# Quantised feed-forward: the second norm's statistics moved from VectorE to ScalarE, and VectorE's steps reordered

**Profile.** One profiled execution on the slowest core, in us unless ns is written; L12 is line 12 of the kernel. 1 busy time (PEld: TensorE's weight loads), 2 busy tenths in 40 slices (PEclk: granted clock), 3 DMA queues, 4 the chain that ended last, 5 costly groups with the idle time before them and its releaser, 6 DMA issues. The chain is left out here.

```text
span 3494.5 us, 49675 instructions
## 1 busy us (share of the span) xinstructions
PE 2850.3 (82%) x18386; PEld 1568.1 (45%) x18386; DVE 2727.2 (78%) x4601; ACT 1948.8 (56%) x3313; POOL 2091.6 (60%) x1175
## 2 busy tenths in 40 slices
PE   7968888576599378999999999999999999658633
PEld 3458777443477223344443444444443444234412
DVE  4667766655211339999999999999999999967598
ACT  3434443543111057778877788778877788425244
POOL 0026565221300318899999999999999999922100
PEclk9968788687699679999999999999999999979856
DMA  1000000101233334444444454444544444420000
GB/s 57 0 2 4 4 4 4 28 1 34 105 129 129 55 114 149 162 151 176 154 151 164 147 178 153 154 154 157 174 156 149 160 151 155 152 71 1 23 6 19
DMA packets 121628, 344.02 MB, mean 98 GB/s; under 512 B 15739, under 2 KB 46610, under 8 KB 120626
## 3 DMA queue, kind: packets, MB, share of 16 engines
q1 hardware_dynamic: 115506, 332.31, 28.1%
q0 software_dynamic: 3072, 6.00, 1.0%
q10 hardware_dynamic: 2816, 2.62, 0.2%
HBM read 328.61 MB, written 14.68 MB: 98 GB/s over the span
## 5 line engine op out<-in xcount | busy, mean ns | idle before, releaser
L2133 POOL TENSOR_TENSOR mb_h<-mb_h,mb_BC 128x1024 f32<-128x1024 f32 x512 | 1217.9, 2401 | 165.5 <-DVE mb_h L2425 165.4
L2425 DVE TENSOR_TENSOR_SCAN mb_h<-mb_dA,mb_bx 128x512 f32<-128x512 f32 x1024 | 1193.9, 1212 | 18.6 <-ACT mb_dA L2288 18.6
L2521 PE MATMUL mb_y<-mb_h,ident 128*128 128x512 f32 x2048 | 950.2, 605 | 116.7 <-POOL mb_h L2133 116.5
L2288 ACT ACTIVATE mb_dA<-mb_delta,mb_A 128x511 f32<-128x511 f32 x1024 | 659.4, 712 | 180.7 <-DVE mb_h L2425 177.4
L2521 PEld LDWEIGHTS mb_y<-mb_h,ident 128*128 128x128 f32 x2048 | 373.8, 190 | 655.9 <-issue 393.7
L2421 DVE TENSOR_TENSOR mb_bx<-mb_du,mb_BC 128x512 f32<-128x512 f32 x1024 | 658.6, 696 | 1.9 <-ACT mb_du L2232 1.9
L250 PE MATMUL mb_p<-mb_xT,mb_in_w 128*128 128x512 f32 x512 | 239.4, 612 | 19.0 <-ACT mb_sz L2192 13.5
L250 PE MATMUL mb_p<-mb_upad,mb_convd 128*128 128x512 f32 x512 | 225.0, 592 | 0.8 <-ACT mb_upad L2180 0.8
L1837 DVE TENSOR_TENSOR me_h<-me_s,me_p 128x320 f32<-128x320 f32 x64 | 31.2, 488 | 221.8 <-ACT me_s L1814 221.8
L1791 POOL DMA_INDIRECT me_y<-expert_results,slot x32 | 31.1, 972 | 259.4 <-DMA expert_results<-me_oe 250.0
L763 POOL COPY rs_vs<-rw_v 128x256 f32<-128x256 f32 x16 | 8.4, 525 | 277.2 <-PEq L81 210.6
(11 more groups left out here) (452 smaller groups left out, 5480.5 us busy)
## 6 DMA issues: line engine op xcount, KB each, us to landing
mb_BC<-mamba_BC SPq DMA_DIRECT2D x256, 1024.0 KB, 5.2
me_W<-in_L_ffn_W SPq DMA_DIRECT2D x24, 1024.0 KB, 9.6
mb_in_w<-in_L_attn_in_proj_w SPq DMA_DIRECT2D x4, 1024.0 KB, 4.9
mb_convd<-in_mamba_taps SPq DMA_DIRECT2D x4, 1024.0 KB, 7.4
expert_rows<-me_zero SPq DMA_DIRECT2D x1, 2560.0 KB, 10.6
x<-in_x SPq DMA_DIRECT2D x4, 512.0 KB, 4.8
me_xe<-expert_rows SPq DMA_DIRECT2D x8, 256.0 KB, 10.7
expert_results<-me_oe ACTq DMA_DIRECT2D x8, 256.0 KB, 7.6
```

The lines of the kernel that those rows point to most:

```text
L2133: tt(hk, hk, buffer(k, it)[:, 1, :, :], ALU.mult).then_inc(*pos(f"hc_{k}{part}"))
L2288: i = av(dA[k % 2][:, c, s, 1:], delta[:, it % 2, mc, 1:], ACT.Exp, scale=A[:, MC * layer(it) + mc, n:n + 1])
L2425: nc.vector.tensor_tensor_scan(h[k % NBUF][:, c, s, :], dA[k % 2][:, c, s, :], bx[s][:, :], 0.0, ALU.mult, ALU.add).then_inc(*dvs(f"sc{s}_ ...
L2521: i = mm(ybank[c][:, :], m.ident[:, :], h[k % NBUF][:, c, s, :], start=False, stop=e == HALF - 1 and s == SU - 1)
```

**Starting point.**

| what | value |
|---|---|
| median time, three runs | 3489.33 us (3488.97 to 3490.24) |
| the profiled execution: its time, its span | 3498.05 us, 3494.5 us |
| busy over the whole span: PE, VectorE (DVE), ScalarE (ACT) | 2850.3, 2727.2, 1948.8 us |
| 3400 to 3430 us, a stretch of this stage: PE, DVE, ACT busy | 11.39, 29.04, 18.02 us |
| 3430 to 3460 us: PE, DVE, ACT busy | 12.94, 28.41, 19.13 us |

**Task.**

```python
def _L1_ffn_ref(x, ln1_g, ln1_b, w1, b1, ln2_g, ln2_b, w2, b2):
    def act_quant_fake(x):
        scale = 127.0 / clip(max(abs(x), axis=-1), 1e-05)
        return clip(round(x * scale), -128.0, 127.0) / scale
    # bitlinear: act_quant_fake(x) @ weight_quant_fake(w).T + b
    h = layernorm(x, ln1_g, ln1_b)
    h = bitlinear(h, w1, b1)                  # 256 -> 1024
    h = jax.nn.gelu(h, approximate=False)
    h = layernorm(h, ln2_g, ln2_b)            # the second norm, over 1024
    h = bitlinear(h, w2, b2)                  # 1024 -> 256
    return h
x = _layernorm(x + _L1_ffn_ref(...))          # the last norm
```

**Modification.** The gelu now also writes a row sum (`accum_out`). ScalarE turns it into the mean with a small copy, and a pass of squared deviations from the mean sums up the variance; each of the three steps waits for the one before, tile by tile. The square root takes the division and epsilon as its scale and bias. VectorE's `second_stats` is gone. ScalarE's `second_sqrt(b + 1)` stands ahead of `scaled(b)`, and VectorE's `first_products(b + 1)` ahead of `second_products(b - 1)`.

```diff
--- before.py
+++ after.py
@@ -2930,7 +2930,8 @@
         q1, q2 = ({n: sb(f"qf_{n}{k}", [P, TPB]) for n in ("max", "scale", "inv")} for k in (1, 2))
         inv2 = sb("qf_inv_2", [P, 2, TPB])
         lna, lnc = ln_buffers(sb, "qf_lna", TPB), ln_buffers(sb, "qf_lnc", TPB)
-        stats, mv, sd, rstd = (sb(f"qf_{n}", s) for n, s in (("stats", [P, TPB, 2, 6]), ("mv", [P, TPB, 2]), ("sd", [P, TPB]), ("rstd", [P, TPB])))
+        sums, mv, sd, rstd = (sb(f"qf_{n}", s) for n, s in (("sums", [P, TPB]), ("mv", [P, TPB, 2]), ("sd", [P, TPB]), ("rstd", [P, TPB])))
+        deviations, epsilon = sb("qf_deviations", [P, TPB, HF]), sb("qf_epsilon", [P, 1])
         bank = [pb(f"qf_p{i}", [P, 512]) for i in range(4)]
         obank = [pb(f"qf_o{i}", [P, 512]) for i in range(2)]
         tbank = [pb(f"qf_t{i}", [P, 1024], BF16) for i in range(2)]
@@ -2940,12 +2941,12 @@
         groups = lambda *names: " ".join(f"{n}{q}" for n in names for q in tl)
         signal = lambda name, steps: Steps(sem(f"qf_{name}"), steps, 2)
         pe1, pe2 = signal("tensor_1", "h1T " + each("h")), signal("tensor_2", "h2T0 " + " ".join(f"h2T{q + 1} o{q}" for q in tl[:-1]) + f" o{TPB - 1}")
-        act0, act1, act2 = signal("scalar_0", "sqrt"), signal("scalar_1", "q h1T " + each("g")), signal("scalar_2", "sqrt")
+        act0, act1, act2 = signal("scalar_0", "sqrt"), signal("scalar_1", "q h1T"), signal("scalar_2", each("g", "mean", "var") + " sqrt")
         actr, act3, act4 = signal("scaled", each("r")), signal("scalar_3", each("q")), signal("scalar_4", "sqrt")
         acth = signal("copies", each("h2T"))
         dve_s = signal("vector_stats1", "stats mean eps")
         dve1 = signal("vector_1", "rstd " + groups("g", "n") + " max clip rec " + each("low") + " inv")
-        dve_e, dve_st = signal("vector_e", each("e")), signal("vector_stats2", "stats mean eps")
+        dve_e = signal("vector_e", each("e"))
         dve2 = signal("vector_2", "rstd " + groups("g", "n") + " max clip rec inv")
         dve3 = signal("vector_3", "res b2 stats mean eps rstd out")
         row = lambda n, w: rows[n][:, :].rearrange("p (o n) -> p o n", o=1).broadcast_to([P, TPB, w])
@@ -2989,12 +2990,20 @@
 
                 def gelu(j):
                     for q in tl:
+                        h = h2[:, j % 2, q, :]
                         a.wait_ge(*dve_e.at(f"e{q}", j))
-                        av(h2[:, j % 2, q, :], h2[:, j % 2, q, :], ACT.Gelu).then_inc(*act1(f"g{q}"))
-
-                def second_sqrt(b):
-                    a.wait_ge(*dve_st.at("eps", b))
-                    av(sd[:, :], sd[:, :], ACT.Sqrt).then_inc(*act2("sqrt"))
+                        if q == 0:
+                            a.wait_ge(*dve2.at(f"g{TPB - 1}", j - 1))
+                        av(h, h, ACT.Gelu, accum_out=sums[:, q:q + 1]).then_inc(*act2(f"g{q}"))
+                        a.wait_ge(*act2.at(f"g{q}", j))
+                        av(mv[:, q, 0:1], sums[:, q:q + 1], ACT.Copy, scale=1.0 / HF).then_inc(*act2(f"mean{q}"))
+                        a.wait_ge(*act2.at(f"mean{q}", j))
+                        av(deviations[:, q, :], h, ACT.Square, scale=-1.0, bias=mv[:, q, 0:1], accum_out=mv[:, q, 1:2]).then_inc(*act2(f"var{q}"))
+
+                def second_sqrt(j):
+                    a.wait_ge(*act2.at(f"var{TPB - 1}", j))
+                    a.wait_ge(*dve2.at("rstd", j - 1))
+                    av(sd[:, :], mv[:, :, 1], ACT.Sqrt, scale=1.0 / HF, bias=epsilon[:, 0:1]).then_inc(*act2("sqrt"))
 
                 def scaled(b):
                     a.wait_ge(*dve2.at("rec", b))
@@ -3017,6 +3026,7 @@
                     a.wait_ge(*dve3.at("eps", b))
                     av(lnc.sd[:, :], lnc.sd[:, :], ACT.Sqrt).then_inc(*act4("sqrt"))
 
+                a.wait_ge(ident_made, 1)
                 first_sqrt(0)
                 first_half(0)
                 gelu(0)
@@ -3030,8 +3040,8 @@
                         last_sqrt(b - 1)
                     if more:
                         gelu(b + 1)
+                        second_sqrt(b + 1)
                         scaled(b)
-                        second_sqrt(b + 1)
                     cast(b)
                     if more:
                         copies(b)
@@ -3039,7 +3049,7 @@
 
             @block.vector
             def _(v):
-                begin(v, dve_s, dve1, dve_e, dve_st, dve2, dve3)
+                begin(v, dve_s, dve1, dve_e, dve2, dve3)
                 tt, stt, tsc = nc.vector.tensor_tensor, nc.vector.scalar_tensor_tensor, nc.vector.tensor_scalar
 
                 def first_stats(j):
@@ -3091,20 +3101,6 @@
                             cols = slice(half * 512, half * 512 + 512)
                             i = stt(h2[:, j % 2, q, cols], bank[2 * (q % 2) + half][:, :], q1["inv"][:, q:q + 1], rows["b1"][:, cols], ALU.mult, ALU.add)
                         i.then_inc(*dve_e(f"e{q}"))
-
-                def second_stats(b):
-                    v.wait_ge(*dve2.at(f"g{TPB - 1}", b - 1))
-                    for q in tl:
-                        v.wait_ge(*act1.at(f"g{q}", b))
-                        for half in range(2):
-                            i = nc.vector.bn_stats(stats[:, q, half, :], h2[:, b % 2, q, half * 512:half * 512 + 512])
-                    i.then_inc(*dve_st("stats"))
-                    v.wait_ge(*dve_st.at("stats", b))
-                    for q in tl:
-                        i = nc.vector.bn_aggr(mv[:, q, :], stats[:, q, :, :])
-                    i.then_inc(*dve_st("mean"))
-                    v.wait_ge(*dve_st.at("mean", b))
-                    tsc(sd[:, :], mv[:, :, 1], LN_EPS, None, ALU.add).then_inc(*dve_st("eps"))
 
                 def second_norm(b):
                     v.wait_ge(*act2.at("sqrt", b))
@@ -3159,6 +3155,7 @@
                         i = tsc(tile(b, q), tile(b, q), lnc.mv[:, q, 0:1], lnc.rstd[:, q:q + 1], ALU.subtract, ALU.mult)
                     i.then_inc(*dve3("out"))
 
+                nc.vector.memset(epsilon[:, :], LN_EPS)
                 nc.vector.tensor_copy(identb[:, :], m.ident[:, :]).then_inc(ident_made, 1)
                 first_stats(0)
                 v.wait_ge(norm_in, 32)
@@ -3167,20 +3164,19 @@
                 first_products(0)
                 for b in range(B):
                     more = b + 1 < B
-                    second_stats(b)
                     if more:
                         first_stats(b + 1)
                     second_norm(b)
                     if more:
                         first_quantised(b + 1)
                     second_largest(b)
-                    if not more:
+                    if more:
+                        first_products(b + 1)
+                    else:
                         last_scaled()
                     if b:
                         second_products(b - 1)
-                    if more:
-                        first_products(b + 1)
-                    else:
+                    if not more:
                         last_copies()
                     if b:
                         last_norm(b - 1)
```

**Predicted.** VectorE was taken to set the pace, busy 29.04 of 30 us in the steady batch. Batch losses of 0.5, 5.6, 10.5 and 5.7 us summed to +22 us, 3511 us; predicted 3510 us, range 3499 to 3519.

**Outcome.** The kernel now needs 0.64% more time.

The changed kernel took 3511.54 us (median of 6 runs, 3508.21 to 3515.92), against 3489.15 us before (6 runs): ratio 1.0064, 95% interval 1.0051 to 1.0077. It is slower by 22.4 us.

What follows compares the result with a forecast made beforehand.

Steps and rivals of the forecast that it cites:

- What comes off VectorE: Statistics, aggregation and epsilon add leave VectorE in the steady batch: 5.4 us a batch, 21.5 us in four; alone, 3468 us.
- The length of the chain: ScalarE's gelu, mean and squares: 2.65 us a tile, 10.6 for four, 12.1 with the sqrt and its table load.
- The late start: ScalarE's gelus wait behind the last norm's square root, no longer overlapping first products; VectorE idles about 10 us.
- Scaling behind the second root: ScalarE's scaling, casts and copies take 15.7 us before the next first root, VectorE's second norm 9.8: about 6 us idle.
- The sum over the turns: Net losses walked through the four batches: about 0.5, 5.6, 10.5 and 5.7 us, together +22 us.
- The way to the other side: Late start or later scaling hidden, gelus overlapping first products: most of 21.5 us saved, about 3475 us; faster, chance 0.05.

**Why the prediction was right, and where it was wrong.**

The forecast was 3510 us, slower; the measurement is 3511.54 us, 22.4 us over before.

**The main cause.** The change makes ScalarE's serial turn (gelu, mean and squares, tile by tile) the path, and starts it late, because the last norm's root stands ahead of it in ScalarE's order. With the statistics on ScalarE, each engine of the pair waits for the other in turn: ScalarE sits idle 12.9 us before the last norm's root, then VectorE 9.7 us before the second norm of batch 2; in batch 3 it is 12.9 and 11.6 us. Moving only that last root behind the gelus and the second root gave 3487.55 us (3487.78 before, ratio 0.9997, 0.9985 to 1.0008) and a stage (from VectorE's first steps on this feed-forward to the end of the span, in one profiled execution of each kernel) of 188.1 us, where the changed kernel's is 208.2 and that of before 187.6.

The forecast time is also nearer than its working: the growth was summed up to 22 us, while the stage grew by 20.6 us. The other 1.8 us of the 22.4 lie outside what the prediction worked out, and that they closed the gap is luck.

**What comes off VectorE** was put at 21.5 us. Its busy time in the stage fell by 20.6 us, and none of it was gained: its waits for ScalarE's roots rose by 41.7 us, from 2.1 to 43.8.

**The length of the chain** was put at 2.65 us a tile. It measured 2.56: gelu 1.06, read of its sum 0.19, mean 0.20, square 1.15, read 0.19, with overlaps. Four tiles with the square root and the loading of its table were put at 12.1 us and took 11.9. The Trainium skill, in "ScalarE: Activation LUTs", section "What ACT_TABLE_LOAD costs", gives an activation with a pointer bias as about 280 ns and 0.833 ns a column, which makes 1.13 us at 1024 columns, an estimate from that page; the trace agrees, as the square took 1.15. Squares of one column in place of 1024 took 0.85 us off a tile and 13.6 us off the stage, time 3496.19 us, and made each of VectorE's four waits before a second norm 3.3 to 3.4 us shorter. So this chain is on the path in every batch. Without any reorder, moving only the statistics made the stage 12.0 us longer (3500.97 us, ratio 1.0042, 1.0026 to 1.0059).

**The late start** was predicted: the last norm's root stands ahead of the gelus, and VectorE now makes its input after the first products. VectorE's order put back, so that this input comes before them again, took 13.0 us off the stage (3494.89 us). The Trainium skill, in "Perfetto Trace Analysis", section "Tensor Engine Instruction (MATMUL, LD_WEIGHTS)", calls ScalarE and VectorE "strict FIFO"; the trace agrees, as in the changed kernel the gelu, whose input was ready at 3393.24 us, ran at 3404.20, behind the waiting root.

**Scaling behind the second root** is the step that failed. ScalarE now scales the hidden values after the second norm's root, and the prediction charged this with "about 6 us more idle" on VectorE before the next first norm, in two turns. Idle times are there, 5.17 and 5.22 us, which is 3.7 and 5.2 us more than before; but the reorder does not cause them as a loss. With VectorE's old order the scaling was timed on both sides of the root. Ahead of it, as in the kernel before, the wait before the first norm fell from 5.03 to 1.70 us and the one before the second norm rose from 3.60 to 8.14, and the stage was 199.6 us, 4.4 longer than with the scaling behind the root. What delays that first norm is all of ScalarE's work ahead of its root, in whichever order. The sum over the turns still came out near, because it only adds up idle times, and the idle time is there, whatever causes it. It had losses of 0.5, 5.6, 10.5 and 5.7 us. Read as the growth up to the second norm of batch 0, the first norm of batch 2, the first norm of batch 3 and the second norm of batch 3, each start counted from the stage's own, the traces give 0.3, 4.2, 9.9 and 6.2.

**The way to the other side** was mis-sized. If the late start were hidden, most of the saving was to stay, about 3475 us. With the late start gone (the last norm's root moved behind the second one, 3487.55 us) the time was that of before: VectorE still waited 23.7 us for ScalarE's roots in its six longest such waits (5.57, 5.76, 5.11, 2.68, 2.05, 2.49), more than the 20.8 us by which its busy time in the stage was below that of before.

The costs depend on each other. VectorE's new order cost 7.2 us with its own statistics (3494.72 us, ratio 1.0026, 1.0016 to 1.0036) and 13.0 us with those of ScalarE. In one line, by the stage: 187.6 before, 199.6 with the statistics moved, 195.2 with the scaling behind the root as well, 208.2 with VectorE's new order on top, 188.1 with the last norm's root moved behind the second one. So VectorE's new order was a cost only while that root stood ahead of the gelus; the old order with the root moved was not run, so what the new order gains by itself then stays open.

**What to carry to other kernels.**

An engine that has a third of its time free (ScalarE was busy 18 to 19 of 30 us in this stage) is not free where the work is put: ask when its turn can start, and who waits for its end. Where an engine runs its steps in order, look at the small steps queued ahead of a long chain; here a root of 0.2 us, whose input another reorder had delayed, let the first gelu of batch 2 start 102.4 us into the stage, and 91.5 with the root moved behind: 10.9 us later. And an idle time in front of a step does not say what a reorder on the other engine costs: follow that engine's whole queue to the step which is waited for.

**What the runs showed of the hardware.**

- A sum written beside an activation is a second instruction of 0.19 us, which starts 0.10 us before the activation ends. The mean, which waits for it, began 1.18 us after the gelu's start, where the gelu is 1.06. The next gelu, which does not wait for the square's read, began 0.10 us before that read ended. Of the 2.56 us of a tile, 0.85 went away with the second pass cut to one column.
- An activation that waits for the one before on its own engine cost little: the mean began 0.03 us after the read's end, the square 0.04 us after the mean's.
- In seven profiled executions the stage began between 3291.2 and 3306.9 us, though nothing ahead of it was changed, while its length came out within 1.6 us of what had been worked out for each of the five experiments; their times were up to 4.1 us below the expected ones. For a change in one stage, the stage's own length was the sharper measure here. How far it varies between executions of one kernel was not measured.
